# Decoder layer on one core: the order of work in the six local attention layers rebuilt on all engines

**Profiler page.** The page is one execution under the profiler, slowest core; times in us unless marked ns, Lnnn a source line. Parts: engine busy times, 40 slices in busy tenths (PEclk is TensorE's granted clock), DMA queues, the critical chain, the costliest instruction groups (busy, mean ns, idle before and its releaser), DMA issues. The chain is left out here.

```text
span 2362.5 us, 70312 instructions
## 1 busy us (share of the span) xinstructions
PE 2204.0 (93%) x26385; PEld 1467.1 (62%) x26385; DVE 1860.9 (79%) x2680; ACT 1707.2 (72%) x3299; POOL 1648.2 (70%) x1553
## 2 busy tenths in 40 slices
PE   5889779999799999999999999999999999999996
PEld 3555446666456666666666666666666666666664
DVE  4899957777678878888888888888888887888884
ACT  5889734544377787787787787787778778778774
POOL 4777833333478778778788787787787787787872
PEclk8999989999999999999999999999999999999997
DMA  2311210000022222222222222222222222322221
GB/s 74 113 58 66 72 52 2 1 1 1 20 63 67 55 78 67 59 74 67 65 69 67 69 64 67 73 60 67 77 55 68 79 54 68 79 53 72 75 53 52
DMA packets 103196, 140.36 MB, mean 59 GB/s; under 512 B 63072, under 2 KB 64096, under 8 KB 102752
## 3 DMA queue, kind: packets, MB, share of 16 engines
q1 hardware_dynamic: 103136, 139.57, 21.8%
HBM read 56.39 MB, written 1.31 MB: 24 GB/s over the span
## 5 line engine op out<-in xcount | busy, mean ns | idle before, releaser
L1802 PE MATMUL f_psA<-f_W,f_xT 128*128 (+1 forms) x1152 | 600.7, 631 | 21.1 <-DVE f_m L1607 13.4
L1607 DVE TENSOR_TENSOR f_m<-f_psA,f_tab 128x1024 f32<-128x1024 f32 x384 | 461.1, 1222 | 119.5 <-ACT f_sq L1468 106.3
L1357 POOL TENSOR_TENSOR f_Pr<-f_Pr,f_rden 128x384 f32<-128x384 f32 x384 | 311.0, 831 | 226.2 <-DVE f_rden L1586 226.2
L1385 POOL TENSOR_TENSOR f_qkr<-f_qkr,f_rn 128x1024 f32<-128x1024 f32 x192 | 361.2, 1902 | 0.2 <-POOL f_rn L1393 0.2
L1802 PEld LDWEIGHTS f_psA<-f_W,f_xT 128*128 128x128 f32 x1152 | 188.3, 189 | 162.9 <-issue 112.5
L1468 ACT ACTIVATE f_sq<-f_psA 128x512 f32<-128x512 f32 x384 | 228.0, 594 | 78.6 <-PE f_psA L1802 75.7
L1773 PEld LDWEIGHTS f_psO<-f_PT,f_V 96*64 96x64 f32 x6144 | 203.7, 138 | 96.5 <-issue 88.4
L1375 POOL TENSOR_TENSOR f_qkr<-f_m 128x512 f32<-128x512 f32 x192 | 244.1, 1271 | 8.2 <-DVE f_m L1607 8.2
L1376 POOL TENSOR_TENSOR f_qkr<-f_m 128x512 f32<-128x512 f32 x192 | 244.5, 1273 | 0.0
L1773 PE MATMUL f_psO<-f_PT,f_V 96*64 96x64 f32 x6144 | 232.1, 228 | 1.8 <-ACT f_PT L1443 1.8
L794 POOL TENSOR_TENSOR x_Es<-x_E 128x512 f32<-128x512 f32 x64 | 81.0, 1266 | 205.8 <-DVE x_E L899 205.8
(11 more groups left out here) (167 smaller groups left out, 4894.6 us busy)
## 6 DMA issues: line engine op xcount, KB each, us to landing
f_V<-f_Vt SPq DMA_DIRECT2D x96, 384.0 KB, 4.2
f_V<-f_Vt SPq DMA_DIRECT2D x96, 256.0 KB, 3.6
f_W<-in_f_W SPq DMA_DIRECT2D x48, 344.0 KB, 3.4
m_Cb<-m_BC_rows SPq DMA_DIRECT2D x64, 256.0 KB, 3.1
f_W<-in_f_W SPq DMA_DIRECT2D x48, 296.5 KB, 4.0
f_V<-f_Vt SPq DMA_DIRECT2D x48, 128.0 KB, 5.3
f_xsA<-xall SPq DMA_DIRECT2D x97, 32.0 KB
f_xsA<-xall SPq DMA_DIRECT2D x97, 31.8 KB
```

What stands on the lines that cost most here:

```text
L1357: pool.tensor_tensor(pv, pv, rv.unsqueeze(3).broadcast_to([P, 2, 2, KEYS]), ALU.mult).then_inc(Pr_ready[g][j], 1)
L1385: pool.tensor_tensor(qv, qv, rv.unsqueeze(3).broadcast_to([P, 2, GH, DH]), ALU.mult).then_inc(qkr_ready[g], 1)
L1607: dve.tensor_tensor(m12[:, j, :, half].rearrange("p m (h d) -> p m h d", d=DH), psA[n % 2][:, :].rearrange("p (h d) -> p h d", d=DH).unsqu ...
L1802: pe.matmul(psA[n % 2][:, :], xT[:, t, :], weights(i, W_QKV + n * 512, 512), start=True, stop=True).then_inc(A_full[n_fill], 1)
```

**Starting point.**

| | before |
| --- | --- |
| median of 3 runs | 2367.09 us (2366.22 to 2367.36) |
| profiled execution, its own time | 2364.26 us |
| its span | 2362.5 us |
| TensorE matmul busy | 2204.0 us, 93% |
| VectorE busy | 1860.9 us, 79% |
| ScalarE busy | 1707.2 us, 72% |
| GpSimd busy | 1648.2 us, 70% |
| granted TensorE clock, mean | 0.983 |
| first and last start of a projection in these layers | 623.7 and 2304.1 us |

**Task.**

```python
DIM, DEPTH, HEADS, DIM_HEAD, WINDOW = 128, 6, 16, 64, 32      # x is (8, 256, 128)

def attn_layer(x, Wqkv, qs, ksc, Wo):
    q, k, v = split_heads(x @ Wqkv)                           # 3 x 1024 columns
    q, k = l2norm(q) * qs, l2norm(k) * ksc
    q = q * cos * scale + rotate_half(q) * sin * scale
    k = k * cos / scale + rotate_half(k) * sin / scale
    out = local_attention(q, k, v)     # each window of 32 sees itself and the one before,
    return merge_heads(out) @ Wo       # mask, sim * 8, softmax, @ v

def ffn_layer(x, g, bln, W1, b1, W2, b2):
    xn = layernorm(x) * g + bln
    a, gate = split(xn @ W1 + b1)                             # 2 x 341
    return a * gelu(gate) @ W2 + b2

for i in range(DEPTH):
    x = attn_layer(shift_tokens(x), ...) + x
    x = ffn_layer(shift_tokens(x), ...) + x
x = layernorm(x_in + x)
```

**Patch.** TensorE's list for a slot is reordered so that projections and other full-size matmuls, transposes of q and k, transposes of probabilities, and scores with products with v each stand together. Both groups of heads are transposed one right after the other, which takes more banks at once: `qk_bank`, `probs_bank` and `out_bank` are new or changed, and the buffer of transposed probabilities, `PT`, holds both groups. Projection 1 of a tile is done in the slot before the others, and the transposed tokens go to `psO` instead of `psD`. The lists of GpSimd, ScalarE, VectorE and SyncE are reordered to match. The residual with bias and the normalisation ahead of the feed-forward move one slot later (a new stage, `c`), and the two halves of the gate are computed in the slot after. The diff is cut to banks, GpSimd's list and TensorE's list.

```diff
-        PT = sb("f_PT", [KEYS, 2, 8, HQ])
+        PT = sb("f_PT", [KEYS, 2, 2, 8, HQ])
...
         def probs_bank(g, half):
 
-            return psP[:, :] if g == half else psS[:, g, :]
+            return psS[:, half, :] if g else (psO[:, :, :].rearrange("p c q -> p (c q)"), psP[:, :])[half]
+
+        def qk_bank(g, half):
+
+            return psS[:, half, :] if g else (psP[:, :], psD[1][:, :])[half]
+
+        def out_bank(g):
+
+            return psP[:, :].rearrange("p (c q) -> p c q", q=P) if g else psO[:, :, :]
 
...
                 q = 1 - t
-                u, v, wu = i * 2 + t, i * 2 + (t - 1), i * 2 + (t - 2)
+                u, v, wu, done = i * 2 + t, i * 2 + (t - 1), i * 2 + (t - 2), i * 2 + (t - 3)
                 if "B" in stages:
                     pool.wait_ge(rn0_ready, v + 1)
                     alone(pool, passed)
                     pool.tensor_scalar(rn[:, :], rn0[:, :], 1e12, None, ALU.min).then_inc(rn_ready, 1)
-                if "C" in stages:
-                    normalise_probs(wu, 1, 0)
-                    normalise_probs(wu, 1, 1)
-                if "B" in stages:
+                    scale(v, q, 1)
                     scale(v, q, 0)
-                    scale(v, q, 1)
-                if "A" in stages:
-                    rotate(u, t, 0)
-                    rotate(u, t, 1)
-                if "B" in stages:
-                    normalise_probs(v, 0, 0)
-                    normalise_probs(v, 0, 1)
                 if "A" in stages:
                     scaled_tables(u + 1, i + t, 1 - t)
                 if "C" in stages:
-                    weights_here(pool, i - 1, share_of(W_O))
-                    pool.wait_ge(x1_ready, wu + 1)
-                    alone(pool, passed)
-                    pool.tensor_tensor(tile_of(i - 1, t), x1[:, t, :], weights(i - 1, W_B2, D), ALU.add).then_inc(x1b_ready, 1)
-                    pool.wait_ge(rstdC_ready, wu + 1)
-
-                    at_least(pool, xn_full, i - 1)
-                    alone(pool, passed)
-                    pool.tensor_scalar(hatC[:, t, :], xsC[:, t, :], momC[:, 0:1], rstdC[:, :], ALU.subtract, ALU.mult).then_inc(hatC_ready, 1)
+                    for g in range(2):
+                        normalise_probs(wu, g, 0)
+                        normalise_probs(wu, g, 1)
+                if "A" in stages:
+                    rotate(u, t, 0)
+                if "c" in stages:
+                    residual_bias(done, i + (t - 2), q)
+                if "A" in stages:
+                    rotate(u, t, 1)
+                if "c" in stages:
+                    normalise_rows(done, i + (t - 2), q)
 
...
 
-                if "E" in stages:
-                    pe.wait_ge(ge_ready, (i - 1) * 3)
-                    if "A" in stages:
-                        pe.wait_ge(xT_ready, u + 1)
-                    w1(0, 2, a_full)
-                if "C" in stages:
-                    transpose_probs(0, wu)
                 if "A" in stages:
                     pe.wait_ge(xT_ready, u + 1)
                     weights_here(pe, i, share_of(W_SCALE))
-                    project(0)
-                    project(1)
+                    at_least(pe, A_free[8], u)
+                    project(u, i, t, 0)
+                    pe.wait_ge(A_free[1], u + 1)
+                    project(u, i, t, 3)
+                if "E" in stages:
+                    pe.wait_ge(ge_ready, (i - 2) * 3 + 1)
+                    w1(0, 2, a_full)
+                if "B" in stages:
+                    transpose_qk(1)
+                    transpose_qk(0)
+                if "A" in stages:
+                    pe.wait_ge(A_free[0], u + 1)
+                    project(u, i, t, 2)
+                    at_least(pe, x1_ready, wu)
+                    transpose_tokens(u + 1, i + t, 1 - t)
+                    pe.wait_ge(A_free[3], u + 1)
+                    project(u, i, t, 5)
                 if "C" in stages:
-                    times_v(0, 0, wu, t)
-                    times_v(0, 1, wu, t)
+                    transpose_probs(1)
+                    transpose_probs(0)
+                if "E" in stages:
+                    if "B" in stages:
+                        pe.wait_ge(A_free[5], v + 1)
+                    else:
+                        pe.wait_ge(A_free[5], ITERS * 2)
+                        pe.wait_ge(h01_ready, (i - 1) * 2)
+                    w1(1, 0, gate_full)
+                    w1(1, 1, gate_full)
+                if "A" in stages:
+                    pe.wait_ge(xT_ready, u + 2)
+                    weights_here(pe, i + t, share_of(W_SCALE))
+                    pe.wait_ge(A_free[9], u + 1)
+                    project(u + 1, i + t, 1 - t, 1)
+                if "B" in stages:
+                    scores(0)
+                if "C" in stages:
+                    times_v(0)
+                    times_v(1)
+                if "B" in stages:
+                    scores(1)
+                if "E" in stages:
+                    pe.wait_ge(ge_ready, (i - 1) * 3)
+                    w1(0, 0, a_full)
+                    w1(0, 1, a_full)
                 if "D" in stages:
                     pe.wait_ge(hatC_ready, (i - 1) * 2)
 
                     pe.wait_ge(x2_done, (i - 2) * 2 + 16)
-                    if "A" not in stages:
-                        pe.wait_ge(xT_ready, ITERS * 2 + 1)
                     for tt in range(TPB):
                         ins = pe.transpose(psD[0][:, tt * P:(tt + 1) * P], hatC[:, tt, :], ident[:, :])
                     ins.then_inc(xn_full, 1)
                 if "A" in stages:
-                    project(2)
+                    pe.wait_ge(A_free[2], u + 1)
+                    project(u, i, t, 4)
                 if "C" in stages:
-                    transpose_probs(1, wu)
-                if "A" in stages:
-                    project(3)
-                if "E" in stages:
-                    pe.wait_ge(ge_ready, (i - 2) * 3 + 2)
-                    w1(0, 0, a_full)
-                    w1(0, 1, a_full)
-                if "D" in stages:
-                    pe.wait_ge(w1_loaded, (i - 1) * 16)
-
-                    pe.wait_ge(xnT_ready, i - 1)
-                    at_least(pe, h01_ready, (i - 2) * 2)
-                    w1(1, 0, gate_full)
-                    w1(1, 1, gate_full)
-                if "B" in stages:
-                    transpose_qk(0)
-                if "D" in stages:
-                    pe.wait_ge(w1_loaded, (i - 1) * 16)
-
-                    pe.wait_ge(xnT_ready, i - 1)
-                    w1(1, 2, gate_full)
-                if "C" in stages:
-                    times_v(1, 0, wu, t)
-                    times_v(1, 1, wu, t)
-                if "B" in stages:
-                    scores(0)
-                    transpose_qk(1)
-                if "C" in stages:
 
                     weights_here(pe, i - 1, share_of(W_2))
-                    pe.wait_ge(O_free[1], wu + 1)
+                    for g in range(2):
+                        pe.wait_ge(O_free[g], wu + 1)
                     for c in range(CH):
                         ins = pe.matmul(psO[:, 0, :], oT[:, t, c, :], weights(i - 1, W_O + c * D, D), start=(c == 0), stop=(c == CH - 1))
                     ins.then_inc(wo_full, 1)
-                if "A" in stages:
-
-                    if "D" in stages:
-                        pe.wait_ge(ge_ready, (i - 1) * 3)
-                    if "E" in stages:
-                        pe.wait_ge(h2_ready, i - 1)
-                    transpose_tokens(u + 1, i + t, 1 - t)
-                if "B" in stages:
-                    scores(1)
-                if "A" in stages:
-                    project(4)
-                    project(5)
+                if "D" in stages:
+                    pe.wait_ge(w1_loaded, (i - 1) * 16)
+                    pe.wait_ge(xnT_ready, i - 1)
+                    w1(1, 2, gate_full)
                 if "E" in stages:
                     weights_here(pe, i - 2, share_of(W_COLS))
-                    pe.wait_ge(h01_ready, (i - 1) * 2)
-                    pe.wait_ge(h2_ready, i - 1)
-                    if "A" in stages:
-                        pe.wait_ge(xT_ready, u + 2)
-                    p = psD[0]
+                    pe.wait_ge(h01_ready, i * 2)
+                    pe.wait_ge(h2_ready, i)
                     for tt in range(TPB):
                         for c in range(3):
-                            ins = pe.matmul(p[:, T2 + tt * D:T2 + (tt + 1) * D], hT[0:FC[c], c, tt * P:(tt + 1) * P],
+                            ins = pe.matmul(psD[0][:, T2 + tt * D:T2 + (tt + 1) * D], hT[0:FC[c], c, tt * P:(tt + 1) * P],
                                             weights(i - 2, W_2 + c * D, D)[0:FC[c], :], start=(c == 0), stop=(c == 2))
                     ins.then_inc(w2_full, 1)
 
...
```

More of the change, by code:

```diff
@@ L1220, in loop_slots @@
             slot(1, 0, "ABC")
-            slot(1, 1, "ABC")
+            slot(1, 1, "ABCc")
             with eng.Fori(2, ITERS) as i:
```

(165 more changed lines are left out.)

230 lines of the change are left out of this document (101 added, 129 removed).

**After the run.** Faster: a run takes 4.0% less time than it did.

The kernel takes 2270.44 us (median of four runs, 2269.03 to 2273.13) against 2366.65 before: ratio 0.9595, 95% interval 0.9583 to 0.9606, 96 us less. The forecast was 2304 us, 63 less. The profiled execution took 2269.04 us, its span 2267.3 us.

What follows compares the result with a forecast made beforehand. The prediction took TensorE to bound the kernel in the local attention layers: 2367 us, less 58 for fewer switches and 5 for waits, gives 2304 us, between 2258 and 2352.

Steps and rivals of the forecast that it cites:

- TensorE bounds the kernel: Local attention layers: TensorE sets the pace, busy 35.02 us of 36.20 in a pair of slots, VectorE next with 29.64.
- the room on VectorE: VectorE in a slot: 14.8 us of work still fits about 17.0, slack 2.2 us where it now has 2.8.
- The count: TensorE's switches between full 128x128 work and partial tiles: 12 or 10 a slot before, 6 after, five fewer.
- The price of a switch, 0.12 us: TensorE, each change between full-size and partial tiles: about 0.12 us, so 0.6 us a slot, 58 us over 96 slots.
- The waits, 5 us gained: TensorE ahead of transposes of probabilities, behind GpSimd's normalisation: 0.3 us a slot; net of new waits, 5 us in all.
- The strongest way to the other side: Waits for four early normalisations and shared score banks: 0.8 us a slot gives 2386 us; chance of slower 0.15.

**Why the prediction was right in direction and too small.**

The main cause of the 96 us is what the prediction named, fewer changes of TensorE between full-size 128x128 work and work in partial tiles. It was sized too small. The kernel went from 2366.65 to 2270.44 us, where 63 us less had been forecast; a pair of slots, of which there are 48, went from 35.22 to 33.16 us.

**TensorE bounds the kernel: right.** Read by starts, that is by the time from the first start of one piece of work to the first start of the next, TensorE waits for other engines only about 1.3 us in a pair before and about 1.4 after. Cutting 1.2 us of GpSimd's work out of every slot of the kernel before left it at 2365.71 us. The prediction took a stretch of 36.20 us for a pair. That makes VectorE's work in a slot 14.8 us, where 29.64 us in 36.20 give 14.4 in a slot of 17.6; the room on VectorE was larger than stated, and nothing in the forecast hangs on it.

**The count: right.** The prediction counted 12 and 10 switches between full-size and partial tiles in the two kinds of slot, and 6 after; the starts show 22 in a pair and 12.

**The price of a switch, 0.12 us: this step was too small.** The prediction took 0.96 us as a projection free of switches and 1.06 as one with a switch behind it. But the 0.96 had a group of transposes ahead of it and already held one share. Between full-size neighbours a projection takes 0.86 us. A group in small tiles costs 0.10 in the full-size work ahead, about 0.16 inside the group and 0.10 in the full-size work behind, 0.35 for two switches. That a switch costs time was shown directly: with four spare transposes in every slot the kernel took 2280.75 us when they stood inside such a group and 2302.21 between full-size work. In the starts of the second the two switches are 0.35 us, 0.17 each. The two times themselves differ by only 0.11 us a switch, close to the prediction's 0.12, because shorter waits elsewhere took up part of the price and the beginning of the layers took longer in the kernel with the transposes inside a group. Ten switches fewer in each of 48 pairs are 84 us by the price in the starts (10 x 0.175 x 48), where the prediction had 58. The tile decides, not the transposing: behind transposes of full 128x128 tiles a projection takes 0.86 us. The Trainium skill, in TensorEngine Tiling (Array Packing), Key Properties, says that a change of tiling mode, as opposed to a change of tile, drains TensorE. That two such changes cost 0.35 us agrees with this; that a drain is what takes the time, the starts cannot show, and from scores in 64x64 tiles to products in 96x64 tiles they show no cost (0.98 us for the product).

Another 0.2 us in a pair was a direct change between two partial shapes: before, products that followed the transposes of q and k took 1.29 us (1522.23 to 1523.52), products behind full-size work 1.08 (1505.51 to 1506.59). That is gone, 10 us more by the starts. No run took it away by itself.

**The waits, 5 us gained: wrong in what waited, small in size.** The prediction had TensorE's waits ahead of the transposes of probabilities put down to GpSimd's normalisation and took 5 us from them. They were waits for the score bank, which VectorE's subtraction leaves last. By the starts the real waits before are about 1.27 us in a pair: 0.48 and 0.21 ahead of these transposes, 0.29 and 0.29 behind the products. After they are about 1.4: the two products between the scores take 2.66 and 2.37 where their content is 1.96, which is 1.11, and some 0.15 stands ahead of projection 5 in each slot. Waits were exchanged, not removed. 84 and 10 us of switches less some 6 for waits, and 3 for start and end, leave about 11 of the 96 us. They seem to lie inside the partial groups, which the count of switches doesn't see. If each phase is taken less its size among its own kind, full-size work lost 1.04 us in a pair (22 and 12 times 0.10), transposes 0.52 (eight groups alone became four of two, 0.13 each) and products 0.79 (1.08, 1.17, 1.29 and 1.17 without their waits, against 0.98). Among these transposes are two groups of q and k in a pair that followed scores, not full-size work, and took the same 0.64. That is 2.35 us in a pair or 113 us; the waits, some 0.3 us more in a pair if two groups that last 0.09 and 0.08 longer in one slot are counted as such, take back 16, and with 3 for start and end 94 of the 96 us are accounted for. This sum is an estimate from the phases, and no run tests it.

**The strongest way to the other side.** The prediction named two waits that could make the kernel slower. The wait of the second scores for VectorE did appear, 0.55 us a slot, but it replaced waits of the same size. No wait for the four normalisations ahead of the first transposes of probabilities is seen in the kernel after.

**What the rest of the change does.** It does not pay by itself. With two groups split again on TensorE only, four more switches a slot and all other lists as after, the kernel took 2362.84 us, 3 us less than before. By the starts about two thirds of the 92 us put back are switches and one third waits. With one group split, the transposes of probabilities, it took 2314.49 us, by 0.64 us of switches and 0.3 of waits in a pair. No run has the new order on TensorE with the other lists as before. With the early projection moved from ahead of the scores to between the products it took 2335.56 us, because then the scores waited for ScalarE to empty the banks of the transposed probabilities. So the early projection covers a wait that the new banks bring with them; that the moved banks hold the other waits level is what the phases suggest, and no run takes them back.

I used starts throughout because matmul ends overlap the next start: a projection listed at 1499.87 for 1.12 us, to 1500.99, is followed at 1500.93. The Trainium skill, in Perfetto Trace Analysis, Tensor Engine Instruction (MATMUL, LD_WEIGHTS), says that the profiler estimates a matmul's end; this trace agrees.

**What to carry to other kernels.**

Where TensorE sets the pace, lay its list out by starts and take as the free size of a piece of work one whose neighbours on both sides have its own shape. Count groups of small tiles, and price each by all three places: the work ahead, the group and the work behind. Before trusting a named releaser, list everything that the instruction waits for and see which ended last; a group joined on one engine pays in full only if the banks let the next step start without a new wait.

**What the runs showed of the hardware.**

- Two switches between full-size work and 64-row transposes cost 0.35 us, and neither the busy share nor the named waits show it: TensorE reads 35.02 us busy of 36.20 before and 35.31 after.
- Transposes of full 128x128 tiles next to projections cost nothing of the kind: the projection behind them takes 0.86 us, as between its own kind.
- A change from one partial shape to another can cost too: 96x64 products take 1.29 us behind transposes of q and k in 64-row tiles, and 0.98 behind scores.
- Between 64x64 scores and 96x64 products no such cost is seen: the first product after the scores takes 0.98 us, and the scores take 0.95 or 1.00 in every place, before and after.
- The first transposes of probabilities of a slot of the kernel before start 0.21 us after VectorE's subtraction ends. That holds whether GpSimd finishes 0.33 us ahead of this start or, with most of its work left out, 1.5 us.
